# A spectral convolution in five matmul stages: the fp16 cast of x moves from ScalarE to a DMA within SBUF

## The diff under test

xhi is no longer written by ScalarE. POOL issues, for each pair of groups, one DMA that reads the float32 slot of xin (4096 bytes of each partition) and writes it as fp16 into two slots of xhi (2048 bytes of each partition). The cast has an own pair of semaphore waits, is issued in turn n for groups n + 22 and n + 23, and xhi grows from four to six slots. To make room, five constant tiles that are used only at the start are laid into `over`.

```diff
@@ -26,7 +26,7 @@
     CPC = 2
     NCH = G // CPC
     XS = 4
-    XH = 4
+    XH = 6
     FR = 4
     assert PO == BANK and RPG == 2 and C == HALF * L and B >= 4 and G == 16
 
@@ -38,7 +38,7 @@
 
 
     AT_1, AT_2, AT_4, AT_5 = G + 1, 1, -(G + 2), -(G + 3)
-    AT_X_HI, AT_X_LO = AT_1 + 3, AT_1 + 3
+    AT_X_HI, AT_X_LO = AT_1 + 5, AT_1 + 3
     TAIL = G + 6
     ALL = B * G
 
@@ -75,16 +75,13 @@
         w_nat = under
         wThi = sb("wThi", [L, HALF, PO], f16)
         wTlo = sb("wTlo", [L, HALF, PO], f16)
-        vt_nat = sb("vt_nat", [L, L], f32)
         vt = sb("vt", [L, 2, P, R], f32)
         neg_vt = sb("neg_vt", [L, 2, P, R], f32)
-        h32 = sb("h32", [L, L], f32)
-        h32q = sb("h32q", [L, L], f32)
         h32xh = sb("h32xh", [L, L], f16)
         h32h = sb("h32h", [L, L], f16)
-        h128 = sb("h128", [L, L], f32)
         h128h = sb("h128h", [L, L], f16)
-        ident = sb("ident", [L, L], f32)
+
+        h32, h32q, h128, ident, vt_nat = [over[:, q // 4, q // 2 % 2, q % 2 * L:(q % 2 + 1) * L] for q in range(5)]
         ps = ctx.enter_context(nc.psum_tensor("ps", [L, 8, BANK], f32))
 
         S1, S2, S4, S5 = 0, 1, 6, 7
@@ -110,7 +107,7 @@
         neg_ready = sem("neg_ready")
         h_ready = sem("h_ready")
         h32x_ready = sem("h32x_ready")
-        xhi_ready = sem("xhi_ready")
+        xhi_in = [sem(f"xhi_in{k}") for k in range(XH // CPC)]
         xlo_ready = sem("xlo_ready")
         step1_done = sem("step1_done")
         f1hi_ready = sem("f1hi_ready")
@@ -168,11 +165,11 @@
                 sp.wait_ge(y_ready, n + CPC)
                 sp.dma_start(out_v[b, :, q, :], xy[:, k % XS, :, :]).then_inc(y_out[k % XS], 16)
 
-            sp.dma_start(h32[:], h_outer).then_inc(h32_in, 16)
+            sp.dma_start(h32, h_outer).then_inc(h32_in, 16)
             for n in range(0, CPC * XS, CPC):
                 load_xin(n)
-            sp.dma_start(ident[:], eye).then_inc(consts_in, 16)
-            sp.dma_start(h128[:], h_inner).then_inc(consts_in, 16)
+            sp.dma_start(ident, eye).then_inc(consts_in, 16)
+            sp.dma_start(h128, h_inner).then_inc(consts_in, 16)
             for c in range(CA):
                 sp.dma_start(h32q[c:L:CA, :], h_outer[c * R:(c + 1) * R, :]).then_inc(consts_in, 16)
             sp.dma_start(vt_nat[0:P * R, :], v_v).then_inc(vt_in, 16)
@@ -259,10 +256,10 @@
             for half in range(HALF):
                 for po in range(P * HALF):
                     mm = nc.tensor.transpose(ps[:, W_BANK + half, po * L:(po + 1) * L],
-                                             w_nat[:, po // HALF, po % HALF, half * L:(half + 1) * L], ident[:])
+                                             w_nat[:, po // HALF, po % HALF, half * L:(half + 1) * L], ident)
             mm.then_inc(w_turned, 1)
             pe.wait_ge(vt_in, 32)
-            nc.tensor.transpose(ps[:, VT_BANK, 0:L], vt_nat[:], ident[:]).then_inc(vt_turned, 1)
+            nc.tensor.transpose(ps[:, VT_BANK, 0:L], vt_nat, ident).then_inc(vt_turned, 1)
             for n in range(CONSTS_AT, G):
                 step1(n)
             pe.wait_ge(h_ready, 2)
@@ -286,16 +283,6 @@
 
         @block.scalar
         def _(act):
-            def x_hi(n):
-                b, g = divmod(n, G)
-                k = g // CPC
-                if g % CPC == 0:
-                    act.wait_ge(xin_in[k % XS], 16 * (NCH // XS * b + k // XS + 1))
-                wait_count(act, step1_done, n + 1 - XH)
-                nc.scalar.copy(xhi[:, n % XH, :, :].rearrange("p c j -> p (c j)"),
-                               xin[:, k % XS, g % CPC * TPB:(g % CPC + 1) * TPB, :].rearrange("p c j -> p (c j)")
-                               ).then_inc(xhi_ready, 1)
-
             def f1_hi(n):
                 b, g = divmod(n, G)
                 act.wait_ge(step1_done, n + 1)
@@ -326,15 +313,12 @@
                 nc.scalar.copy(f7hi[:, n % 2, :], ps[:, bank_4(n), :]).then_inc(f7hi_ready, 1)
 
             act.wait_ge(h32_in, 16)
-            nc.scalar.copy(h32xh[:], h32[:]).then_inc(h32x_ready, 1)
-            for n in range(XH):
-                x_hi(n)
+            nc.scalar.copy(h32xh[:], h32).then_inc(h32x_ready, 1)
             for n in range(CONSTS_AT):
                 f1_hi(n)
-                x_hi(n + XH)
             act.wait_ge(consts_in, 16 * (2 + CA))
-            nc.scalar.copy(h32h[:], h32q[:]).then_inc(h_ready, 1)
-            nc.scalar.activation(h128h[:], h128[:], ACT.Copy, scale=H_SCALE).then_inc(h_ready, 1)
+            nc.scalar.copy(h32h[:], h32q).then_inc(h_ready, 1)
+            nc.scalar.activation(h128h[:], h128, ACT.Copy, scale=H_SCALE).then_inc(h_ready, 1)
             act.wait_ge(w_turned, 1)
             nc.scalar.activation(wThi[:], ps[:, W_BANK:W_BANK + HALF, :], ACT.Copy, scale=W_SCALE).then_inc(wT_hi, 1)
             act.wait_ge(vt_turned, 1)
@@ -344,15 +328,12 @@
                                      scale=scale).then_inc(vt_ready, 1)
             for n in range(CONSTS_AT, G):
                 f1_hi(n)
-                x_hi(n + XH)
             f2_hi(0)
             f1_hi(G)
             act.wait_ge(neg_ready, 1)
             for n in range(ALL + TAIL):
                 if 0 <= n - 1 < ALL:
                     from_step3(n - 1, 1)
-                if n + AT_X_HI < ALL:
-                    x_hi(n + AT_X_HI)
                 if n < ALL:
                     from_step3(n, 0)
                 if n + AT_2 < ALL:
@@ -440,9 +421,18 @@
 
         @block.gpsimd
         def _(pool):
+            def cast_x(n):
+
+                slot = n // CPC % XS
+                pool.wait_ge(xin_in[slot], 16 * (n // CPC // XS + 1))
+                wait_count(pool, step1_done, n + CPC - XH)
+                pool.dma_start(xhi[:, n % XH:n % XH + CPC, :, :].rearrange("p q c j -> p (q c j)"),
+                               xin[:, slot, :, :].rearrange("p c j -> p (c j)")
+                               ).then_inc(xhi_in[n // CPC % (XH // CPC)], 16)
+
             def x_lo(n):
                 g = n % G
-                pool.wait_ge(xhi_ready, n + 1)
+                pool.wait_ge(xhi_in[n // CPC % (XH // CPC)], 16 * (n // XH + 1))
                 nc.gpsimd.tensor_tensor(
                     xlo[:, n % XH, :, :].rearrange("p c j -> p (c j)"),
                     xin[:, g // CPC % XS, g % CPC * TPB:(g % CPC + 1) * TPB, :].rearrange("p c j -> p (c j)"),
@@ -473,7 +463,11 @@
                                         f6hi[:, b % 2, :, g * RPG:(g + 1) * RPG, :],
                                         ALU.subtract).then_inc(f6lo_ready, 1)
 
+            for n in range(0, XH - CPC, CPC):
+                cast_x(n)
             for n in range(AT_X_LO):
+                if n % CPC == 0 and n + XH - CPC < AT_X_HI:
+                    cast_x(n + XH - CPC)
                 x_lo(n)
             for n in range(ALL + 1):
                 if n < ALL:
@@ -482,6 +476,8 @@
                     f6_lo(n - 1)
                 if n < ALL:
                     f6_hi(n)
+                if n % CPC == 0 and n + AT_X_HI < ALL:
+                    cast_x(n + AT_X_HI)
                 if n + AT_X_LO < ALL:
                     x_lo(n + AT_X_LO)
```

## What the kernel has to compute

```python
f1 = jnp.einsum('bchw,wk->bchk', x, H)
f2 = jnp.einsum('bchw,hk->bckw', f1, H)
f3 = v[:, None, None, :, :] * f2[None]
f4 = jnp.einsum('poc,pbchw->pbohw', W, f3)
f5 = jnp.sign(f4) * jnp.maximum(jnp.abs(f4) - T[:, None, None, :, :], 0.0)
f6 = f5.sum(axis=0)
f7 = jnp.einsum('bchw,wk->bchk', f6, H) / n
f8 = jnp.einsum('bchw,hk->bckw', f7, H) / n
return f8 + x
```

## Baseline

| | |
|---|---|
| time, median of 3 runs | 2407.12 us (2403.92 to 2407.56) |
| profiled execution, its own time | 2408.38 us |
| its span | 2406.6 us |
| mean granted TensorE clock | 0.991 |
| busy: PE, ACT, DVE, POOL | 97%, 97%, 90%, 86% |
| DMA queue of SyncE, share of 16 engines | 56.8% |
| bytes moved | 407 MB, 169 GB/s |
| chain that ended last | ACT 86%, PE 6%, issue 5%, DVE 3% |

### Its profile

How to read it: one execution, slowest core, us unless ns; L and a number is a source line. 1 busy time by engine, 2 the same in 40 slices (tenths; PEclk the granted TensorE clock), 3 DMA queues, 4 the chain that set the end, 5 groups by cost and what they waited for, 6 DMA issues and landing times.

```text
span 2406.6 us, 54169 instructions
## 1 busy us (share of the span) xinstructions
PE 2341.6 (97%) x19465; PEld 1396.9 (58%) x19465; DVE 2165.9 (90%) x4098; ACT 2335.9 (97%) x5127; POOL 2080.4 (86%) x2052
## 2 busy tenths in 40 slices
PE   6899999999999999999999999999999999999995
PEld 4455565556555655555556555655565556555553
DVE  4799999999999999999999999999999999999985
ACT  7999999999999999999999999999999999999983
POOL 6988888888888888888888888888888888888861
PEclk8999999999999999999999999999999999999997
DMA  5255655655656556556565565565655655656446
GB/s 146 80 171 167 181 173 170 184 166 177 180 166 182 174 170 184 168 175 179 166 182 173 171 183 166 177 179 167 182 173 170 184 167 176 179 167 181 141 114 175
DMA packets 800312, 407.01 MB, mean 169 GB/s; under 512 B 12464, under 2 KB 800048, under 8 KB 800048
## 3 DMA queue, kind: packets, MB, share of 16 engines
q1 hardware_dynamic: 800048, 403.56, 56.8%
HBM read 269.29 MB, written 134.22 MB: 168 GB/s over the span
## 4 chain that ended last, share of the span: by engine, by line
ACT 86%; PE 6%; issue 5%; DVE 3%; DMA 0%; POOL 0%; SPq 0%; ACTq 0%
ACT over L318 20%; ACT under L320 18%; ACT ps L317 13%; ACT f1hi L302 10%; ACT f2hi L307 9%; ACT f7hi L326 8%; ACT xhi L295 7%; PE ps L228 1%; PE ps L231 1%; PE ps L229 1%; DVE f7lo L399 1%; PE ps L242 1%; DVE over L386 1%; DVE f2lo L378 1%; PE ps L250 0%
## 5 line engine op out<-in xcount | busy, mean ns | idle before, releaser
L454 POOL TENSOR_TENSOR f<-over,under 128x512 f32<-128x512 f32 x512 | 651.8, 1273 | 271.6 <-DVE over L393 271.6
L228 PE MATMUL ps<-wTlo,f2hi 128*128 128x512 f16 x2048 | 777.0, 379 | 12.3 <-DVE f2lo L378 12.3
L229 PE MATMUL ps<-wThi,f2hi 128*128 128x512 f16 x2048 | 776.9, 379 | 0.0
L386 DVE SCALAR_TENSOR_TENSOR over<-ps,vt,over 128x256 f32<-128x256 f32 x1024 | 495.6, 484 | 191.5 <-ACT under L320 188.7
L231 PE MATMUL ps<-wThi,f2lo 128*128 128x512 f16 x2048 | 609.6, 379 | 0.0
L320 ACT ACTIVATE under<-ps,neg_vt 128x256 f32<-128x256 f32 x1024 | 604.6, 590 | 0.0
L446 POOL TENSOR_TENSOR xlo<-xin,xhi 128x512 f16<-128x512 f32 x512 | 593.5, 1161 | 10.8 <-ACT xhi L295 10.8
L318 ACT ACTIVATE over<-ps,neg_vt,vt 128x256 f32<-128x256 f32 x1024 | 597.7, 584 | 0.0
L471 POOL TENSOR_TENSOR f6lo<-f,f6hi 128x512 f16<-128x512 f32 x512 | 593.8, 1160 | 0.1
L317 ACT ACTIVATE ps<-ps,vt 128x256 f32<-128x256 f32 x1024 | 484.5, 473 | 21.3 <-PE ps L231 18.4
L393 DVE SCALAR_TENSOR_TENSOR over<-ps,neg_vt,over 128x256 f32<-128x256 f32 x1024 | 486.8, 475 | 0.7
(11 more groups left out here) (33 smaller groups left out, 3622.8 us busy)
## 6 DMA issues: line engine op xcount, KB each, us to landing
xin<-in_x_dram SPq DMA_DIRECT2D x256, 512.0 KB, 4.3
xy<-in_x_dram SPq DMA_DIRECT2D x256, 512.0 KB, 6.5
out_dram<-xy SPq DMA_DIRECT2D x256, 512.0 KB, 5.4
under<-in_W_dram SPq DMA_DIRECT2D x2, 256.0 KB, 3.2
h<-in_h_outer_dram SPq DMA_DIRECT2D x1, 64.0 KB, 1.8
ident<-in_eye_dram SPq DMA_DIRECT2D x1, 64.0 KB, 5.6
h<-in_h_inner_dram SPq DMA_DIRECT2D x1, 64.0 KB, 4.0
h32q<-in_h_outer_dram SPq DMA_DIRECT2D x4, 16.0 KB, 3.1
```

What stands on the lines that cost most here:

```text
L228: nc.tensor.matmul(bank, f2hi[:, n % 2, k, half, :], wTlo[:, half, :], start=(half == 0), stop=False)
L229: nc.tensor.matmul(bank, f2hi[:, n % 2, k, half, :], wThi[:, half, :], start=False, stop=False)
L454: nc.gpsimd.tensor_tensor(f6[:, n % 2, :, :].rearrange("i k o -> i (k o)"), over[:, n % FR, :, :].rearrange("i k o -> i (k o)"), under[:, ...
```

## Forecast, written ahead of the run

ScalarE was taken to bound the loop at 4.54 us a group, then POOL at 4.46 with its new issues: 0.08 x 512 = 41 us saved, 2407 - 41 = 2366 us, range 2320 to 2470 us.

## Timing with the edit

Change in run time: +0.48%.

The changed kernel takes 2417.66 us (median of 4 runs, 2415.66 to 2418.59), the kernel before 2407.06 us (2403.92 to 2407.56): a ratio of 1.0048, 95% interval 1.0033 to 1.0063. It is slower by about 11 us, where 41 us of gain were forecast. The profiled execution took 2415.66 us, its span is 2413.9 us, 7.3 us more than the 2406.6 us of before. The interval of the ratio doesn't reach 1, so the loss, though small, is clear of the noise.

The account below looks back on a forecast made before the run.

Parts of the forecast that it names:

- The cast on ScalarE bounds the loop: In the loop the chain of waits runs almost wholly through ScalarE; removing the cast takes 9.2%, about 0.4 us a group.
- Behind ScalarE the limits are each engine's own work: TensorE 4.38 us, VectorE 4.2, POOL 4.06 and its issues: In the loop, 4.54 us a group less each engine's waits; TensorE alone as limit would save 80 us, giving about 2328.
- An issue costs POOL 0.8 us, so POOL becomes the limit at 4.46 us: On POOL, one issue for two groups adds 0.4 us to 4.06 us a group, leaving a saving of 41 us.
- The copy on the DMA engines is hidden: On DMA engines busy 57%, the copy, every 9 us and issued two groups ahead of use, was expected to be hidden.
- The strongest way to the other side is an issue of 1.2 us or more: On POOL, 4.66 us a group and about 2470 us; break-even at 0.96 us an issue; chance of slower 0.34.

## Looking back

### Why the prediction was wrong

The forecast was a gain of 41 us; the measured outcome is a loss of 11 us, 0.48%. Two steps failed. The loop gave 8.7 us and not 41, because the next limit was not an engine's own work but a round of waits only 0.0155 us a turn below; that is the larger part of the miss. And the start, which the sum left out, cost 16.3 us; that turned the small gain into a loss. The time lies inside the stated range of 2320 to 2470 us by luck: its upper end was there for an expensive issue on POOL, which did not happen. Point by point:

- **"The cast on ScalarE bounds the loop": right, but by a hair.** ScalarE needs 4.53 us a group with the cast. The next limit stood at 4.525 us, and the two together took 4.5405 us.
- **"Behind ScalarE the limits are each engine's own work: TensorE 4.38 us, VectorE 4.2, POOL 4.06 and its issues": this is the step that failed in the loop.** The figure for TensorE is right (with the round of waits broken a turn takes 4.366 us; 4.54 - 0.15 is 4.39 and 0.15 x 512 is 77 where 4.38 and 80 were written, which changes nothing). But the largest of the engines' own works is not the next limit. There is a round of waits through three engines: step 3 of group n on TensorE, then ScalarE's three passes, then VectorE's add, f2lo, add, f1lo, residual, add and f7lo, then TensorE's step 4, half a step 3, step 5 and the next half step 3. It takes 9.03 us and closes after two turns, so 4.515 us a turn in a stretch around 1205 us, 4.525 us on average. The wait of TensorE for f7lo, 0.15 us a group in the profile of before, was read as slack that the relief of ScalarE would set free. It was the place where this round closes, and it stayed (0.60 us for step 4 with the wait, 0.45 without). With nobody casting x in the loop at all, neither ScalarE nor a DMA, a turn still takes 4.525 us; with f7lo made ahead of the residual and an add on VectorE, which takes 1.06 us out of the round, it takes 4.366 us and the kernel 2323.6 us.
- **"An issue costs POOL 0.8 us, so POOL becomes the limit at 4.46 us": mis-sized.** An issue takes 0.57 us, 0.28 us a group, and POOL still waits 52 us in 1200 us. By the sum's own way it would need 4.06 + 0.28 = 4.34 us, just under TensorE's 4.366.
- **"The copy on the DMA engines is hidden": right in the loop**, where a turn takes 4.525 us with the DMA's cast and with no cast at all, and wrong in the start, where the first subtraction on POOL starts at 12.0 us instead of 6.1 us.
- **The start: missing from the sum, and the main cause of the loss.** All 512 groups were given the loop's saving, and the first 22, which are cast before the loop, were not looked at. There the casts lie on the path: from the fourth on, each waits for a step 1 that POOL's own subtraction released just before, 1.64 us in a pair of 4.49 us, so that step 3 of the first group starts at 50.4 us instead of 34.1 us. With the casts of the first 22 groups back on ScalarE it starts at 36.2 us and the kernel takes 2402.57 us instead of 2417.66. With the issue merely moved between two subtractions it starts at 43.1 us and the kernel takes 2409.99 us. TensorE's lower clock in the start (granted 0.50 from 34 to 54 us) lengthens the waits there from 1.22 to 1.64 us.
- **"The strongest way to the other side is an issue of 1.2 us or more": not what happened.** The loss came from the start.

The sum with what was measured, in spans: + 16.3 us for the start, - 8.7 us for the loop (0.0155 us a turn over most of it), - 0.3 us for the end: + 7.3 us. The medians differ by 11 us; the profiled execution of the changed kernel was its fastest (2415.66 us), that of the kernel before slower than all its others (2408.38 us).

That ScalarE's relief has a value of its own once the round is broken is also shown: with f7lo early, the kernel that casts on ScalarE takes 2386.12 us and the one that casts by DMA 2323.6 us, 62.5 us or 2.6% less, its late start included.

### What to carry to other kernels

When the busiest engine is relieved, the next limit is not only the next engine's work: follow the waits that remain once around, across engines and turns, and divide by the turns that the round spans. A wait of an engine that seems to have slack can be the place where such a round closes, and the order of operations on another engine can be what shortens it. And look at the start and the end of a pipelined kernel separately: an operation that runs far ahead of its use in the loop can lie on the path there, above all where it waits for something that the same engine has only just released.

### What the runs showed of the hardware

A casting DMA issued by POOL holds it for 0.57 us. The new line's own view in the kernel after (ns min/median/max, and us to landing):

```profile
L429 POOL DMA_DIRECT2D xhi<-xin x256: 527/567/691, 5.7 to 2265.3; - x128
...
DMA to landing us min/median/max: 2.9/6.0/7.8
```

The Trainium skill, page "SBUF — State Buffer", section "A bandwidth-pool intuition that's wrong (but worth ruling out)", gives about 620 ns for a DMA issued by GpSimd alone and about 3100 ns beside a VectorE copy that holds the port which the two engines share; it names no cast. The 567 ns here are near the first figure, with VectorE busy 93% of the loop. Only the very first issue took 691 ns, at 5.7 us in the start, and none of the 255 others more than 579 ns, so no run here shows the longer one.

The queue's 36864 packets are 144 for each of the 256 casts: 128 of 2048 bytes, one for each partition, and 16 of 4 bytes. The Trainium skill, page "DMA: Bandwidth & Descriptors", section "The descriptor swizzle", has for a transfer of 1 MiB to 128 partitions 8 data descriptors and one for completion on the write side of each of 16 engines, which is 16 x 9 = 144: the trace agrees, for a cast and a smaller transfer.

Landing took 6.0 us in the median of all casts, but 3.5 us in the median of the first 11. The other queue's loads of xy went from 6.5 to 7.9 us to landing and the DMA engines' share in the loop from 59% to 75%; nothing in the loop waited for either.
